# Probabilities times values in fp32 on 64x64 quarters of TensorE, and centred q,k weights in the second of two transformer layers

## What was changed

Probabilities are turned and kept as one fp32 tile, values as one fp32 tile with a column of ones behind each head's 18. Each head and sequence is one fp32 product with a 64x64 stationary operand and 19 moving columns: 32 products of a tile in place of 80. All splitting of probabilities and values goes. For the second layer the head means of the q,k columns are subtracted from the weights and the bias once, by VectorE, ahead of the casts of these weights; ScalarE then copies q,k out of PSUM (`keep_qk`). GpSimd multiplies its power result with the gains, so VectorE's end of the head norm has two products, not three, and it stands behind `normalise` in the list of slots 2a and 2b.

```diff
+        # GpSimd, head_scale
+            pool.tensor_tensor(rg[:, :, :], rq[:, 0:H].unsqueeze(2).to_broadcast([P, H, HD]),
+                               gg[:, :].unsqueeze(1).to_broadcast([P, H, HD]), ALU.mult).then_inc(S["qk_rg"], 1)
-        def value_mid(t, p):
...
         # ScalarE
         def weights_qkv(l):
             act.wait_ge(S["raw_qkv_in"], 16 * 14 * (l + 1))
             previous(act, S["v_mm"], TILES * l)
+            if l:
+                act.wait_ge(S["wqkv_cent"], 3)
...
-            cast(v1[p][:, :, 0:2 * HD], bF[:, 2, 0:D].rearrange("p (a n) -> p a n", a=HP), S["v_h"])
+            cast(vs[p][:, :, 0:HD], bF[:, 2, 0:D].rearrange("p (h d) -> p h d", h=H), S["v_h"])
+        def keep_qk(t, p):
+            act.wait_ge(S["qk_mm"], at(t + 1))
+            previous(act, S["qk_g"], t - 1 - TILES)
+            cast(qks2[p][:, :, :, :], bF[:, 0:2, 0:D].rearrange("p a (h d) -> p a h d", h=H), S["qk_cent"])
...
-            cast(pTh[:, 4 * i:4 * i + 4, :], bB[:, i, :].rearrange("p (a n) -> p a n", a=HP // 2), S[f"pT_h{i}"])
+            cast(pT[:, 4 * i:4 * i + 4, :], bB[:, i, :].rearrange("p (a n) -> p a n", a=HP // 2), S[f"pT_h{i}"])
...
         # TensorE
         def pv(t, par, i, mlp):
-            pe.wait_ge(S["v_l"], at(t + 1))
-            pe.wait_ge(S["v_m"], at(t + 1))
+            pe.wait_ge(S["v_h"], at(t + 1))
             pe.wait_ge(S[f"pT_h{i}"], at(t + 1))
-            pe.wait_ge(S[f"pT_l{i}"], at(t + 1))
-            for a in range(i * HP // 2, (i + 1) * HP // 2):
-                for n, (p, v) in enumerate(((pTh, v1[par]), (pTh, v2[par]), (pTh, v3[par]), (pTl, v1[par]), (pTl, v2[par]))):
+            for a in range(HP // 2):
+                cols = slice((i * HP // 2 + a) * VW, (i * HP // 2 + a + 1) * VW)
+                for h in range(2):
+                    q = slice(h * N, (h + 1) * N)
+                    head = 2 * (2 * a + i) + h
                     for b in range(2):
                         rows = slice(b * N, (b + 1) * N)
-                        w = v.shape[2]
-                        c = (a if b else a % (HP // 2)) * (2 * HD + 1)
-                        pair = 2 * (a % (HP // 2)) + i
-                        last_ = pe.matmul(bB[:, 2 if b else i, c:c + w], p[rows, a, :], v[rows, pair, :], start=(n == 0),
-                                          stop=(n == 4), skip_group_check=True)
+                        last_ = pe.matmul(bB[q, 2 * b, cols], pT[rows, i * HP // 2 + a, q], vs[par][rows, head, :], start=True,
+                                          stop=True, skip_group_check=True)
...
         # VectorE
+        def centre_weights():
+            dve.wait_ge(S["raw_qkv_in"], 16 * 14 * 2)
+            groups = [rawA[0:n, k, 0:2 * D].rearrange("p (g d) -> p g d", d=HD) for n, k in ((P, 0), (P, 1), (96, 2))]
+            means = [wmean[0:n, k, :] for n, k in ((P, 0), (P, 1), (96, 2))]
+            for w, m in zip(groups, means):
+                i = dve.tensor_reduce(m, w, AX.X, ALU.add)
...
+            for m in means:
+                i = dve.tensor_scalar(m, m, 1.0 / HD, None, ALU.mult)
...
+            for w, m in zip(groups, means):
+                i = dve.tensor_tensor(w, w, m.unsqueeze(2).to_broadcast([m.shape[0], 2 * H, HD]), ALU.subtract)
+            i.then_inc(S["wqkv_cent"], 1)
         def weights_qkv(l):
+            if l:
+                centre_weights()
...
-        def head_norm(t, p):
-        def split_v(t, p):
-        def low_v(t, p):
-        def low_p(t, i):
         def head_norm_end(t, p):
-            dve.tensor_tensor(qks2[p][:, 0, :, :], qks2[p][:, 0, :, :], heads(rq[p])[:, 0, :, :], ALU.mult)\
...
+            dve.tensor_tensor(qks[:, 1, :, 0:HD], qks2[p][:, 1, :, :], rq[:, H:2 * H].unsqueeze(2).to_broadcast([P, H, HD]), ALU.mult)
+            dve.tensor_tensor(qks[:, 0, :, 0:HD], qks2[p][:, 0, :, :], rg[:, :, :], ALU.mult).then_inc(S["qk_g"], 1)
...
         def slot_2b(s, back, layout, entry, mlp):
             if entry is not None:
                 moments_one(s, entry, 3)
-            low_p(t + 1, 0)
+            if entry is not None:
+                norm_one(s, entry, 3)
+            normalise(t + 1)
+            if entry is not None:
+                low_y(t + 3)
             if layout[1] is not None:
                 head_norm_end(t + 2, 0)
-            low_p(t + 1, 1)
```

More of the change, by code:

```diff
@@ L46 @@
 CH = H * SLOT // P
+VW = HD + 1
 MC = FF // P
@@ L136, in program @@
     gg = sb("gg", [P, HD])
+    cbias = sb("cbias", [3 * H, HD])
+    cbiasH = sb("cbiasH", [3 * H, HD], F32R)
+    cbiasL = sb("cbiasL", [3 * H, HD])
+    cmean = sb("cmean", [2 * H, 1])
+    rg = sb("rg", [P, H, HD])
     ys = [sb(f"ys{j}", [P, 3 * P]) for j in range(2)]
@@ L147, in program @@
     prob = sb("prob", [P, H * N])
[L148 to L151, removed]
+    pT = sb("pT", [P, HP, P])
+    vs = [sb(f"vs{j}", [P, H, VW]) for j in range(2)]
     mx = sb("mx", [P, H])
@@ L171, in program @@
     adab = shared[0:1, :]
+    wmean = shared[:, 0:6 * H].rearrange("p (k g) -> p k g", k=3)
     mask = sb("mask", [96, 2])
     *qks2, sq = (shared[:, 2 * a * D:2 * (a + 1) * D].rearrange("p (a h d) -> p a h d", a=2, h=H) for a in range(3))
-    s1 = sb("s1", [P, 2 * H])
     s2 = [sb(f"s2{j}", [P, 2 * H]) for j in range(2)]
-    mu = sb("mu", [P, 2 * H])
-    rq = [sb(f"rq{j}", [P, 2 * H]) for j in range(2)]
+    rq = sb("rq", [P, 2 * H])
     bF, bB, bM = (ctx.enter_context(nc.psum_tensor(f"bank{c}", [P, n, 512], F32)) for c, n in zip("FBM", (3, 3, 2)))
@@ L196, in program @@
         gate1_out yTh bcg1 bcg2 mod2_out qk_set v_h q_lay k_lay exps0 exps1 pT_h0 pT_h1 oT_h y2T_h gate2_out qk_sq
-        stats aggr scaled normed spread yTl v_r v_l maxed0 maxed1 shifted0 shifted1 pT_l0 pT_l1 recip onormed ospread oT_l
-        gated resid stats2 aggr2 scaled2 normed2 spread2 y2T_l gated2 resid2 qk_sum qk_mean qk_cent qk_var qk_unit
-        eps1 rstd1 eps2 rstd2 v_m qk_eps qk_rstd qk_g g_made stored
+        stats aggr scaled normed spread yTl maxed0 maxed1 shifted0 shifted1 recip onormed ospread oT_l
+        gated resid stats2 aggr2 scaled2 normed2 spread2 y2T_l gated2 resid2 qk_cent qk_var
+        eps1 rstd1 eps2 rstd2 qk_eps qk_rstd qk_rg qk_g g_made stored
+        cbias_cent wqkv_cent
     """.split()}
@@ L278, in load_qkv_out @@
                     sp.dma_start(dst, src).then_inc(S["raw_qkv_in"], 16)
-                sp.dma_start(rawA[96:97, 2, lo:hi], io[Bi[name][l]].rearrange("(a n) -> a n", a=1))\
+                centred = l == 1 and name == "qkv"
+                if centred:
+                    sp.wait_ge(S["cbias_cent"], 5)
+                sp.dma_start(rawA[96:97, 2, lo:hi], cbias[:, :] if centred else io[Bi[name][l]].rearrange("(a n) -> a n", a=1))\
                     .then_inc(S["raw_qkv_in"], 16)
-                sp.dma_start(rawA[97:98, 2, lo:hi], biasL[:, BIAS[name][0]:BIAS[name][1]])\
+                sp.dma_start(rawA[97:98, 2, lo:hi], cbiasL[:, :] if centred else biasL[:, BIAS[name][0]:BIAS[name][1]])\
                     .then_inc(S["raw_qkv_in"], 16)
@@ L321, in _ @@
                 load_bias(1)
+                sp.dma_start(cbias[:, :], io[Bi["qkv"][1]].rearrange("(p n) -> p n", n=HD)).then_inc(S["g_in"], 16)
                 for dst, name in ((gq, "L1_cond_g_q"), (gk, "L1_cond_g_k")):
@@ L362, in _ @@
             pool.wait_ge(S["sel_made"], g + 1)
-        pool.wait_ge(S["g_in"], 32)
+        pool.wait_ge(S["g_in"], 48)
         pool.tensor_tensor(gg[:, :], gq[:, :], gk[:, :], ALU.mult).then_inc(S["g_made"], 1)
@@ L378, in head_scale @@
             pool.wait_ge(S["qk_eps"], at(t + 1))
-            pool.tensor_tensor(rq[p][:, :], s2[p][:, :], half[:, 0:2 * H], ALU.pow).then_inc(S["qk_rstd"], 1)
-        def value_mid(t, p):
[L382 to L386, removed]
+            previous(pool, S["qk_g"], t)
+            pool.tensor_tensor(rq[:, :], s2[p][:, :], half[:, 0:2 * H], ALU.pow).then_inc(S["qk_rstd"], 1)
+            pool.wait_ge(S["qk_rstd"], at(t + 1))
+            pool.tensor_tensor(rg[:, :, :], rq[:, 0:H].unsqueeze(2).to_broadcast([P, H, HD]),
+                               gg[:, :].unsqueeze(1).to_broadcast([P, H, HD]), ALU.mult).then_inc(S["qk_rg"], 1)
         def hidden(s, c):
@@ L408, in slot_1a @@
             row_scale(t, 1, S["eps2"], S["rstd2"], S["aggr2"])
-            value_mid(t + 2, 0)
             if mlp is not None:
@@ L420, in slot_1b @@
             row_scale(t + 1, 1, S["eps2"], S["rstd2"], S["aggr2"])
-            value_mid(t + 3, 1)
         def slot_2a(s, back, layout, entry, mlp):
@@ L433, in slot_2a @@
             hidden(s, 6)
-            if entry is not None:
-                value_mid(t + 2, 0)
             row_scale(t, 1, S["eps2"], S["rstd2"], S["aggr2"])
@@ L455, in wanted @@
         def wanted(l):
-            return [(1, 0), (2, -2), (2, 0), (2, 1), (2, 2), (2, 3), (2, 4)] + [(2, n - TILES) for n in (3, 4)] * l
```

(96 more changed lines are left out.)

3 lines of the change are left out of this document (removed).

## What the kernel has to compute

```python
def _L1_cond_ref(x, c, w_mod, b_mod, w_qkv, b_qkv, g_q, g_k, w_proj, b_proj, w1, b1, w2, b2):
    mod = jax.nn.swish(c) @ w_mod + b_mod
    sh_msa, sc_msa, g_msa, sh_mlp, sc_mlp, g_mlp = jnp.split(mod, 6, axis=1)
    xn = _ln(x) * (1 + sc_msa[:, None, :]) + sh_msa[:, None, :]
    qkv = xn @ w_qkv + b_qkv
    qkv = qkv.reshape(B, N, 3, NH, HD).transpose(2, 0, 3, 1, 4)
    q, k, v = (qkv[0], qkv[1], qkv[2])
    q = _ln(q, g_q)                      # mean and variance over the 18 of a head; not in layer 0
    k = _ln(k, g_k)
    attn = jax.nn.softmax(jnp.einsum('bhqd,bhkd->bhqk', q, k) * HD ** (-0.5), axis=-1)
    o = jnp.einsum('bhqk,bhkd->bhqd', attn, v)
    o = o.transpose(0, 2, 1, 3).reshape(B, N, H) @ w_proj + b_proj
    x = x + g_msa[:, None, :] * o
    xn2 = _ln(x) * (1 + sc_mlp[:, None, :]) + sh_mlp[:, None, :]
    h = jax.nn.gelu(xn2 @ w1 + b1, approximate=True)
    return x + g_mlp[:, None, :] * (h @ w2 + b2)
```

## The kernel as it stood

| what | value |
|---|---|
| median of three runs | 807.29 us (802.9 to 807.87) |
| profiled execution, and its span | 802.98 us, 801.2 us |
| busy over the span | TensorE 685.6 us (86%), VectorE 570.6 us (71%), ScalarE 351.6 us (44%), GpSimd 340.8 us (43%) |
| 94 to 374 us (first layer's steps), 280 us | TensorE busy 266.84, VectorE 205.00; granted clock 0.94 |
| 374 to 420 us (change of layers), 46 us | TensorE busy 33.68, VectorE 31.56; granted clock 0.85 |
| 420 to 780 us (second layer's steps), 360 us | TensorE busy 310.98, VectorE 280.23; granted clock 0.88 |
| VectorE lines 1338, 1307, 1312 (low parts of probabilities and values) | 43.8, 14.5, 14.4 us |
| VectorE lines 1276, 1278, 1281 (head means, second layer) | 12.1, 3.0, 13.2 us |
| GpSimd line 385 (middle part of the values) | 14.8 us |
| ScalarE's cast of 128x576 out of PSUM (first layer's q,k) | 656 ns each |

### One profiled run, no edit

One profiled execution on the slowest core, in us unless ns is written; L12 is line 12 of the kernel. 1 busy time (PEld: TensorE's weight loads), 2 busy tenths in 40 slices (PEclk: granted clock), 3 DMA queues, 4 the chain that ended last, 5 costly groups with the idle time before them and its releaser, 6 DMA issues.

```text
span 801.2 us, 21956 instructions
## 1 busy us (share of the span) xinstructions
PE 685.6 (86%) x8507; PEld 596.3 (74%) x8507; DVE 570.6 (71%) x1340; ACT 351.6 (44%) x666; POOL 340.8 (43%) x492
## 2 busy tenths in 40 slices
PE   3984498999999999988678697989899898989787
PEld 1563366898999999888667695878788686878677
DVE  3547545787877878787578678788888888878540
ACT  1333324556556464665144254443525344453421
POOL 4000001534434342615457156484646575573504
PEclk9988659999999999998798786999989898989879
DMA  8060404000000000000020000000000000000000
GB/s 211 11 229 2 101 1 149 2 3 2 0 0 1 0 0 0 0 0 2 1 84 2 1 2 2 16 2 2 15 0 15 0 15 0 15 0 13 3 4 28
DMA packets 11191, 18.68 MB, mean 23 GB/s; under 512 B 2010, under 2 KB 9150, under 8 KB 11140
## 3 DMA queue, kind: packets, MB, share of 16 engines
q1 hardware_dynamic: 11140, 17.98, 7.6%
HBM read 15.59 MB, written 2.36 MB: 22 GB/s over the span
## 4 chain that ended last, share of the span: by engine, by line
PE 43%; DVE 15%; issue 8%; ACT 5%; POOL 5%; DVEq 0%; POOLq 0%; ACTq 0%
PE bankM L928 11%; PE bankF L765 9%; PE bankM L913 6%; PE bankB L856 3%; PE bankB L765 2%; PE bankB L771 2%; PE bankB L876 2%; DVE prob L1334 2%; PE bankF L790 2%; DVE mx L1328 2%; DVE ys L1240 2%; PE bankB L848 1%; DVE os L1374 1%; PE bankM L923 1%; POOL rq L379 1%
## 5 line engine op out<-in xcount | busy, mean ns | idle before, releaser
L913 PE MATMUL bankM<-y2T,W 128*128 128x256 f32 x1008 | 154.3, 297 | 8.4 <-ACT gl L585 7.6
L913 PEld LDWEIGHTS bankM<-y2T,W 128*128 128x128 f32 x1008 | 132.8, 195 | 12.1 <-ACT gl L585 10.0
L370 POOL TENSOR_SCALAR ve<-mv 128x1 f32<-128x1 f32 x64 | 18.1, 283 | 229.5 <-DVE mv L1228 227.7
L395 POOL TENSOR_TENSOR hl<-gl,hh 128x256 fp32r<-128x256 f32 x144 | 108.5, 753 | 12.0
L765 PE MATMUL bankF<-Wqkv,yT 128*128 128x288 f32 x672 | 104.2, 309 | 7.9 <-DVE yT L1264 7.6
L765 PEld LDWEIGHTS bankF<-Wqkv,yT 128*128 128x128 f32 x672 | 97.3, 199 | 11.0 <-issue 10.8
L928 PE MATMUL bankM<-W2h,hh 128*128 128x288 f32 x288 | 103.9, 361 | 0.0
L928 PE MATMUL bankM<-W2l,hh 128*128 128x288 f32 x288 | 90.7, 315 | 0.0
L928 PE MATMUL bankM<-W2h,hl 128*128 128x288 f32 x288 | 90.2, 313 | 0.0
L379 POOL TENSOR_TENSOR rq<-s,half 128x32 f32<-128x32 f32 x16 | 89.1, 5566 | 1.3
L393 POOL TENSOR_SCALAR hh<-gl 128x256 fp32r<-128x256 f32 x144 | 60.8, 422 | 60.2 <-issue 47.7
(11 more groups left out here) (126 smaller groups left out, 1426.3 us busy)
## 6 DMA issues: line engine op xcount, KB each, us to landing
rawC<-in_L_cond_w_dram SPq DMA_DIRECT2D x2, 1296.0 KB
X<-in_x_dram SPq DMA_DIRECT2D x4, 576.0 KB, 8.4
rawA<-in_L_cond_w_dram SPq DMA_DIRECT2D x4, 576.0 KB
out_dram<-X SPq DMA_DIRECT2D x16, 144.0 KB, 1.7
X<-in_L_cond_ada_w_dram SPq DMA_DIRECT2D x2, 648.0 KB
rawA<-in_L_cond_w_mod_dram SPq DMA_DIRECT2D x2, 648.0 KB
rawA<-in_L_cond_qkv_w_dram SPq DMA_DIRECT2D x2, 432.0 KB
rawA<-in_L_cond_w_dram SPq DMA_DIRECT2D x6, 144.0 KB
```

The lines of the kernel that those rows point to most:

```text
L370: pool.tensor_scalar(ve[n][:, :], mv[n][:, 1:2], EPS, None, ALU.add).then_inc(eps_sem, 1)
L395: pool.tensor_tensor(hl[:, c, :], gl[:, c % 3, :], hh[:, c, :].bitcast(F32), ALU.subtract)\
L913: i = pe.matmul(bM[:, c % 2, 0:2 * P], W1[:, a, c * P:(c + 1) * P], y2T[:, b, :], start=(n == 0), stop=(n == len(PASSES) - 1))
```

## On the chip

Change in run time: +0.81%.

The changed kernel takes 809.68 us (median of 20 runs, 805.63 to 812.39) where the kernel before, timed beside it, takes 802.65 us (median of 20): ratio 1.0081, 95% interval 1.0062 to 1.0100. It is 0.8% slower. Its profiled execution took 806.59 us, with a span of 804.7 us.

What follows compares the result with a forecast made beforehand. TensorE was taken to set the end. From waits, clock, first layer and centring, -12 - 3 - 6.5 - 8 - 4 + 5 = -28.5 us gave about 779 us; predicted 780 us, range 764 to 802.

Steps and rivals of the forecast that it cites:

- the product is even: TensorE's product of probabilities and values: 1.0 to 1.5 us for a tile against 1.25, minus 8 to plus 8 us over 32 tiles.
- fewer gaps lift the clock by 8 us: TensorE in the second layer: fewer gaps should lift its clock, a gain of about 8 us.
- The centring, about 5 us: Change of layers: VectorE's six passes over 128x576 and three small ones add about 5 us, with the casts waiting behind.
- The 6.51 us in which the product waited should go: TensorE's product waits 6.51 us behind the head norm's end; this wait should go, counted as 6.5 us gained.
- 12 us of the wait for the second norm's rows: Second layer: 12 of TensorE's 16.0 us wait should go, as the norm stands behind deleted work in VectorE's list.
- 3 us of the exponentials: Second layer: only 3 of TensorE's 18.2 us wait for exponentials should go, as the softmax chain remains.
- 80 of the 101 us of VectorE's deleted work: VectorE loses low parts and head means, about 101 us, 80 of them claimed in or near the second layer.
- The first layer gave a little, where 4 us were forecast: First layer, where TensorE is busy for 267 of 280 us: little to give, a gain of 4 us.
- The strongest way to slower that I named: Quarters' fp32 weight loads don't overlap: 2.3 us for each tile, 815 us; slower by over 1% was given 0.08.

## Looking back

### Why the prediction was wrong

**The main cause.** The forecast was 28.5 us faster, 780 us; the kernel became 0.8% slower, 809.7 against 802.7 us. The change had three effects of 1 to 2% each. The fp32 product in itself makes the kernel slower: with only the form of the product changed and all splitting kept it took 817.5 against 804.6 us, ratio 1.0183, and TensorE's clock stayed at half speed (1.2 in place of 2.4 GHz) for 68.3 us instead of 34.1 in the five steady steps, 515.9 to 738.4 us before, of the second layer. The removal of the splitting gives that back: with the whole product change (splitting gone, and the end of the head norm later in VectorE's list) but the head means taken as before, the kernel took 801.6 against 802.9 us, ratio 0.9972, no clear difference. What remains is the fold, by which the head means are subtracted from the weights and the bias once, and its price is the place of this centring: VectorE's passes over the weights stand ahead of ScalarE's casts at the change of layers. With them moved to the second step and all else kept, the kernel took 802.5 against 804.6 us, ratio 0.9987 in place of 1.0081. That one placement is thus worth 0.9%, the whole of the measured loss. It does not bring the forecast gain: without it the kernel is as fast as before, because the gains that were counted on did not come.

**The step that failed first: the product is even, and fewer gaps lift the clock by 8 us.** In length at full speed the product was even: 1.12 against 1.27 us for a tile, within the 1.0 to 1.5 us expected. At half speed, where the prediction had no figure, it was not: 1.91 against 1.46 us. The gain of 8 us that fewer gaps should give by a higher clock came out with the other sign. TensorE did have less idle time in the five steady steps, 20.3 against 24.1 us, but its granted clock there fell from 0.92 to 0.87, and the steps take 228.4 us in place of 222.5. Every step there has a half-speed stretch that begins in the gaps around the softmax. With the bf16 product it lasted 6.8 us and ended from 0.7 us before to 0.2 us after that product's end, in the ten steady steps of two kernels (the one before, and one with the fold alone); with the fp32 product it ended 3.3 to 6.6 us after it in the twenty steps of four kernels (the changed one, the one without the fold, the one with only the form changed, and the one with the centring early), and lasted 10.2 or 13.7 us. TensorE had no gap over 0.3 us from 578.1 to 602.7 us in the changed kernel, and stayed at half speed until 590.6. The Trainium skill, page "TensorE: Matmul & The Clock Gate", section "What's actually happening", says that the default state is throttled and that activity releases it; the falls in this trace agree, since each comes in gaps, but the rises show that a TensorE without gaps is not enough. What in the form matters was not found, and stays open: with the product behind three more feed-forward chunks four of five stretches lasted 13.7 to 17.1 us (826.7 us in all), and with six wide bf16 products beside it all five lasted 13.7 us (823.9 us).

**"The centring, about 5 us".** The passes took 4.6 us (349.29 to 353.85), so the size of the work was right. Its effect was larger: TensorE waited for 6.38 us, and 10.2 us at half speed came with it. Without the fold the largest wait there was 0.9 us and no half speed followed; with the centring early, 0.9 us and a stretch of 3.4 us. The step of the change of layers takes 60.6 us in the changed kernel, 50.9 without the fold and 52.8 with the centring early, so the fold costs 9.7 us there and not 5. The wait and the clock behind it should have been one term.

**"The 6.51 us in which the product waited should go".** In the kernel before, the low part of the probabilities stood behind the head norm's end on VectorE, which waited for GpSimd's power of -1/2. The wait did not go: the head norm's end was moved out of the way, but GpSimd's list holds the scale of another norm behind the same power, that of the rows for the next q,k,v product. The timeline of the changed kernel shows who ends the wait:

```profile
381.27 5.45 POOL L388 TENSOR_TENSOR rq<-s,half 128x32 f32<-128x32 f32 x1
386.80 0.67 POOL L390 TENSOR_TENSOR rg<-rq,gg 128x288 f32<-128x288 f32 x1
387.56 0.22 POOL L378 TENSOR_SCALAR ve<-mv 128x1 f32<-128x1 f32 x1
387.86 0.57 POOL L380 TENSOR_TENSOR rs<-ve,half 128x1 f32<-128x1 f32 x1
388.54 0.51 DVE L1282 SCALAR_TENSOR_TENSOR ys<-ys,rs,bankF 128x288 f32<-128x288 f32 x1 [7.95 <-POOL rs L380]
```

TensorE's wait, now for these rows, is 7.35 us, 0.84 more than before. GpSimd's new product of 0.67 us, for which the sum had nothing, is most of that: without the fold, and so without this product, it is 6.51 us again, behind the same power and scale:

```profile
382.13 0.90 PE L758 MATMUL bankF<-ident,ys 128*128 128x128 f32 x3 [6.51 <-DVE ys L1227]
```

**"12 us of the wait for the second norm's rows, 3 us of the exponentials".** 4.2 us and nothing: of TensorE's waits between 420 and 780 us, those for the second norm's rows fell from 16.0 to 11.8 us, and those for the exponentials stayed at 18.2. The first term could not have been 12 us. One of the ten waits for the second norm's rows makes up 6.25 of the 16.0 us, and it stands behind VectorE's low part of a feed-forward weight (2.56 and 1.35 us), which itself waits for ScalarE's cast; the change touches none of this. Before:

```profile
453.87 2.56 DVE L1194 TENSOR_TENSOR W<-rawA,W 128x2304 fp32r<-128x2304 f32 x1 [2.23 <-ACT W L469]
...
459.85 0.90 PE L771 MATMUL bankB<-ident,ys 128*128 128x128 f32 x3 [6.25 <-DVE ys L1242]
```

After:

```profile
452.02 2.56 DVE L1236 TENSOR_TENSOR W<-rawA,W 128x2304 fp32r<-128x2304 f32 x1 [2.58 <-ACT W L467]
...
457.99 0.90 PE L785 MATMUL bankB<-ident,ys 128*128 128x128 f32 x3 [6.25 <-DVE ys L1284]
```

The other nine waits did shrink, from 9.7 to 5.5 us, in the steady steps from 1.13 to 0.52 us each. With the fold alone they stay at 1.14 us there, and without the fold four of five are 0.66 to 0.68 us, so most of it is the removed splitting. Nor were 80 of the 101 us of VectorE's deleted work in the second layer: the low parts, 72.7 us, run in both layers alike, so it was about 65. The fold's relief of VectorE was worth nothing in the steady steps even by itself: with the fold alone they took 222.4 us against 222.5 before, at 19 us less VectorE work. VectorE's list was shorter, but the chain of scores, maximum, shift and exponential that ends these gaps is untouched.

**What was right.** The first layer gave a little, where 4 us were forecast: a steady step there went from 37.1 to 36.6 us, which makes about 3 us in six steps; that its last step starts 6.2 us earlier in the profile is in part the start of the kernel, which varies from run to run (128.6 to 136.1 us to the first feed-forward product in eight profiles). The strongest way to slower that I named, weight loads of the quarters that do not overlap, with 2.3 us for a tile and 815 us in all, was not it: at full speed the product takes 1.12 us. The forecast also counted from 807.3 us, the median of three runs; that of twenty is 802.7.

**On the busy share.** TensorE's busy time in the steady steps rose by 9.6 us while its records fell by 159. The Trainium skill, page "Perfetto Trace Analysis", section "Identifying the Most-Contended Engine", says that the busy share of matmuls is not a good measure of how near a kernel is to its limit, because pipelined instructions look smaller in a trace. This trace agrees that it is a poor measure, for another reason: at the lower clock the products took longer.

### What to carry to other kernels

Before you count work removed from an engine as a gain, find the chain that ends the bottleneck's waits, and check that the work stood on it: here the fold took 19 us from VectorE in five steps and left their time as it was. Look at the single waits behind a total, too: one of ten was 6.25 of 16.0 us and out of reach of the change. Preparation folded into weights should run long before the weights are needed, in a stretch whose end another engine sets; in front of the casts it cost its own length and the clock behind it. And a replacement for a small product has to be tried in the place where it runs: about equal length at full speed (1.12 against 1.27 us) said nothing here of how long the clock, once fallen, stays down.

### What the runs showed that I had not expected

- TensorE can be without gaps for 12 us and stay at half speed: from 578.1 to 590.6 us in the changed kernel. With the bf16 product it was back at full speed 6.4 us after its last gap (582.0 to 588.4 us in the kernel before).
- The half-speed stretches of the steady steps follow a pattern of each kernel: 6.8 us in every step with the bf16 product, 10.2 and 13.7 us by turns with the fp32 product and the splitting gone, 13.7 us in every step with the fp32 product and the splitting kept.
- Six wide bf16 products at half speed in a step lengthened five steps from 228.4 to 238.0 us, 1.9 us for each, more than the 1.5 us that was reckoned for them at half speed; the half-speed stretches grew to 13.7 us in all five.
